# A Mamba-style mixer with experts: masked decay terms ahead of the squares, rows normalised in place, and one head group in another PSUM bank

### What does this kernel compute?

```python
z, xBC, dt = split(u @ W_in.T)                  # 1024, 1024 + 64 + 64, 8 columns
dt = softplus(dt + dt_bias)
x, B, C = split(silu(causal_conv(xBC, W_conv) + b_conv))   # 8 heads of 128, state of 64
A_dt = -exp(A_log) * dt
Y_diag = einsum('bclhn,bcshn,bhcls,bcshp->bclhp', C, B, exp(segsum(A_dt)), x * dt)
states = einsum('bclhn,bhcl,bclhp->bchpn', B, exp(A_last - A_cumsum), x * dt)   # carried from chunk to chunk
Y_off = einsum('bclhn,bchpn,bhcl->bclhp', C, states, exp(A_cumsum))
g = (Y_diag + Y_off + x * D) * silu(z)
x = x + (g * rsqrt(mean(g * g) + eps) * norm_w) @ W_out.T
normed = layernorm(x)                           # goes to the gates and to the experts
```

### Which lines change?

There are now two buffers AH (one for each chunk) and one AL. The terms AH[0], AL and AH[1] of block n + 1 are written by GpSimd between `keep` and `squares` of block n; the fourth, AL of the second chunk, is written at the start of block n + 1's turn, once the first two decay products have read AL. The last block is no longer an exception that uses uH and uL. Head group 1 writes LB[0] and not YB[1], group 2 writes YB[1] and group 3 YB[0], with the waits that go with it. XN is gone: ScalarE normalises X2 in place after the store of X2 to `out` has landed, the second store and the turn read X2, and X2 is loaded again after the turn. One staged piece of the output weights is loaded after the third gate piece has left the shared buffer.

```diff
--- before.py
+++ after.py
@@ -101,6 +101,7 @@
 
         bank = [ctx.enter_context(nc.psum_tensor(f"bank{k}", [P, 512], F32)) for k in range(8)]
         TP, IP, LB, YB = bank[0:2], bank[2:4], bank[4:6], bank[6:8]
+        HB = YB[0], LB[0], YB[1], YB[0]
 
         WH, WL = sb("WH", [P, DC, PROJ - HEADS], F32R), sb("WL", [P, DC, PROJ - HEADS], F32R)
         WD = sb("WD", [P, DC, 2 * HEADS], F32R)
@@ -132,9 +133,8 @@
         SM = sb("SM", [P, 4, P])
         SN = sb("SN", [P, 4, P])
         S = [[sb(f"S{b}", [P, 4, P]), SM] for b in range(2)]
-        AH, AL = sb("AH", [P, HEADS, P], F32R), sb("AL", [P, HEADS, P], F32R)
+        AH, AL = [sb(f"AH{q}", [P, HEADS, P], F32R) for q in range(Q)], sb("AL", [P, HEADS, P], F32R)
         X2 = sb("X2", [P, Q, DM])
-        XN = sb("XN", [P, Q, DM])
         XNT = M[:, 1, :, :].rearrange("p (c k) l -> p c (k l)", c=DC)
 
         DT = [sb(f"DT{b}", [P, Q * HEADS]) for b in range(2)]
@@ -161,7 +161,7 @@
         M_flat = M[:, :, :, :].rearrange("p q h l -> p (q h l)")
         stage_rest = M_flat[:, 0:DC * REST].rearrange("p (c n) -> p c n", c=DC)
         stage_x = [flat(t)[:, k * DI:(k + 1) * DI] for t in (XC[1], XD) for k in range(2)]
-        stage_z = [flat(SZ)[:, 0:DI], flat(SZ)[:, DI:2 * DI], flat(XN), M_flat[:, DC * REST:DC * REST + DI]]
+        stage_z = [flat(SZ)[:, 0:DI], flat(SZ)[:, DI:2 * DI], flat(X2), M_flat[:, DC * REST:DC * REST + DI]]
         stage_pack, stage_low = flat(SM)[0:LO + HEADS, :], SN[:, 2, :]
 
         stage_out = [flat(XC[1])[:, 0:2 * DM], flat(X2), flat(CD), BD[:, :, :, :].rearrange("p q h s -> p (q h s)")]
@@ -233,11 +233,9 @@
         def last(n):
             return known(n) and n == BLOCKS - 1
 
-        def terms(n, q):
-
-            if last(n) and q == 1:
-                return [flat(x).rearrange("p (h l) -> p h l", h=HEADS) for x in (uH, uL)]
-            return AH[:, :, :], AL[:, :, :]
+        def terms(q):
+
+            return (AH[q][:, :, :], AL[:, :, :])
 
 
         PR, SC, LS, HOT = (flat(XC[0])[:, k * NT * EXPERTS:(k + 1) * NT * EXPERTS].rearrange("p (t e) -> p t e", e=EXPERTS) for k in range(4))
@@ -282,10 +280,13 @@
                 sp.dma_start(stage_z[c], w_in[c * P:(c + 1) * P, 0:DI]).then_inc(d_wz[c], 16)
             sp.dma_start(stage_pack, table[0:LO + HEADS, C_PACK:C_PACK + 4 * P]).then_inc(d_late, 16)
             sp.dma_start(stage_low, table[:, C_LOW:C_LOW + P]).then_inc(d_late, 16)
-            sp.wait_ge(v_wx, 2)
-            for k in range(HEADS // 2):
+            def load_out(k):
                 sp.dma_start(stage_out[k].rearrange("p (h n) -> p h n", h=2), w_out[2 * k * P:2 * (k + 1) * P, :].rearrange("(h p) n -> p h n", p=P)
                              ).then_inc(d_late, 16)
+
+            sp.wait_ge(v_wx, 2)
+            for k in (0, 2, 3):
+                load_out(k)
 
             def load_x2(n, b):
 
@@ -293,18 +294,22 @@
                     sp.wait_ge(v_wo, 4)
                 at(sp, d_x2, n * 16)
                 at(sp, d_xn, n * 16)
+                at(sp, p_gt, n * 2)
                 sp.dma_start(X2[:, :, :], u_rows[bass.ds(rows(n, b), BT), :].rearrange("(q p) d -> p q d", p=P)).then_inc(d_r, 16)
 
             def store(n, b):
                 sp.wait_ge(v_out, (n + 1) * 2)
                 sp.dma_start(out_d[bass.ds(rows(n, b), BT), :].rearrange("(q p) d -> p q d", p=P), X2[:, :, :]).then_inc(d_x2, 16)
                 sp.wait_ge(a_xn2, (n + 1) * 2)
-                sp.dma_start(xn_d[bass.ds(rows(n, b), BT), :].rearrange("(q p) d -> p q d", p=P), XN[:, :, :]).then_inc(d_xn, 16)
+                sp.dma_start(xn_d[bass.ds(rows(n, b), BT), :].rearrange("(q p) d -> p q d", p=P), X2[:, :, :]).then_inc(d_xn, 16)
 
             def step(n, b):
                 front, back, end, more = parts(n, b)
                 if more and front:
                     load_u(n + 1, 1 - b)
+                if n == 0:
+                    sp.wait_ge(g_wz, 3)
+                    load_out(1)
                 if end:
                     store(n - 2, b)
                 if back:
@@ -323,18 +328,25 @@
         @block.gpsimd
         def _(pool):
 
-            def step(n, b):
+            def masked(n, b, q, low):
+                src = (A1L if low else A1H)[b]
+                pool.tensor_tensor(
+                    terms(q)[low],
+                    src[:, q * HEADS:(q + 1) * HEADS].bitcast(F32).rearrange("p (h o) -> p h o", o=1).to_broadcast([P, HEADS, P]),
+                    up.rearrange("p (o l) -> p o l", o=1).to_broadcast([P, HEADS, P]), ALU.mult).then_inc(g_a, 1)
+
+            def masks(n, b):
+
                 pool.wait_ge(v_dt, (n + 1) * 2)
-                for q in range(Q):
-                    if last(n) and q == 1:
-                        pool.wait_ge(p_piece, BLOCKS * NC)
-                    elif not (known(n) and n == 0 and q == 0):
-                        pool.wait_ge(p_seg, (n * Q + q) * 2)
-                    for part, src in zip(terms(n, q), (A1H[b], A1L[b])):
-                        pool.tensor_tensor(
-                            part,
-                            src[:, q * HEADS:(q + 1) * HEADS].bitcast(F32).rearrange("p (h o) -> p h o", o=1).to_broadcast([P, HEADS, P]),
-                            up.rearrange("p (o l) -> p o l", o=1).to_broadcast([P, HEADS, P]), ALU.mult).then_inc(g_a, 1)
+                at(pool, p_seg, n * 4)
+                masked(n, b, 0, 0)
+                masked(n, b, 0, 1)
+                masked(n, b, 1, 0)
+
+            def last_mask(n, b):
+                pool.wait_ge(p_seg, n * 4 + 2)
+                masked(n, b, 1, 1)
+
             def mix(n, s):
 
                 pool.wait_ge(a_l, n * 4 + s + 1)
@@ -361,10 +373,12 @@
                 pool.tensor_tensor(XC[b][:, pair(0)[0], :], XC[b][:, pair(0)[0], :], XC[b][:, pair(0)[1], :], ALU.add).then_inc(g_sq, 1)
 
             def both(n, b):
-                step(n, b)
+                last_mask(n, b)
                 for s in range(2 * Q):
                     mix(n, s)
                 keep(n, b)
+                if n + 1 < BLOCKS:
+                    masks(n + 1, 1 - b)
                 squares(n, b)
 
 
@@ -372,6 +386,7 @@
                 pool.wait_ge(a_wz, c + 1)
                 pool.tensor_tensor(WL[:, c, 0:DI], stage_z[c], WH[:, c, 0:DI].bitcast(F32), ALU.subtract).then_inc(g_wz, 1)
             pool.wait_ge(d_const, 16)
+            masks(0, 0)
             for n in range(BLOCKS):
                 both(n, n % 2)
 
@@ -459,7 +474,7 @@
                 for c in range(DC):
                     for q in range(Q):
                         mm = nc.tensor.transpose(TP[c // 2][:, (c % 2) * BT + q * P:(c % 2) * BT + (q + 1) * P],
-                                                 XN[:, q, c * P:(c + 1) * P], ident)
+                                                 X2[:, q, c * P:(c + 1) * P], ident)
                     if c % 2:
                         mm.then_inc(p_gt, 1)
 
@@ -502,7 +517,7 @@
                     pe.wait_ge(v_ece, n + 1)
                 else:
                     pe.wait_ge(a_l, n * 4 + s - 1)
-                high, low = (x[:, half * 4:half * 4 + 4, :].rearrange("p h l -> p (h l)") for x in terms(n, q))
+                high, low = (x[:, half * 4:half * 4 + 4, :].rearrange("p h l -> p (h l)") for x in terms(q))
                 nc.tensor.matmul(LB[half][:, :], lowR[:, :], high, start=True, stop=False)
                 nc.tensor.matmul(LB[half][:, :], lowR[:, :], low, start=False, stop=True).then_inc(p_seg, 1)
 
@@ -530,16 +545,22 @@
 
                 pe.wait_ge(g_m, (n + 1) * 4) if g == 0 else None
                 pe.wait_ge(v_cd, (n + 1) * 2) if g == 0 else None
-                if g < 2:
-                    pe.wait_ge(v_s, n * 8 + 4 * g + 4)
+
+
+                if g == 0:
+                    pe.wait_ge(v_s, n * 8 + 4)
+                elif g == 1:
+                    pe.wait_ge(a_l, n * 4 + 4)
+                elif g == 2:
+                    pe.wait_ge(v_s, n * 8 + 8)
                 else:
-                    pe.wait_ge(v_y, n * 4 + g - 1)
+                    pe.wait_ge(v_y, n * 4 + 1)
 
 
                 def within(first):
                     for k, h in enumerate(pair(g)):
                         for q in range(Q):
-                            mm = nc.tensor.matmul(YB[g % 2][:, k * BT + q * P:k * BT + (q + 1) * P], XD[:, q, h * P:(h + 1) * P], M[:, q, h, :],
+                            mm = nc.tensor.matmul(HB[g][:, k * BT + q * P:k * BT + (q + 1) * P], XD[:, q, h * P:(h + 1) * P], M[:, q, h, :],
                                                   start=first and k == 0 and q == 0, stop=not first and k == 1 and q == Q - 1)
                     return mm
 
@@ -547,7 +568,7 @@
                     for k, h in enumerate(pair(g)):
                         half = slice(64 * (h % 2), 64 * (h % 2) + 64)
                         for q in range(Q):
-                            mm = nc.tensor.matmul(YB[g % 2][:, k * BT + q * P:k * BT + (q + 1) * P], S[b][q][half, h // 2, :],
```

(11 more changed lines are left out.)

### What did one profiled run look like?

One profiled execution on the slowest core, in us unless ns is written; L12 is line 12 of the kernel. 1 busy time (PEld: TensorE's weight loads), 2 busy tenths in 40 slices (PEclk: granted clock), 3 DMA queues, 4 the chain that ended last, 5 costly groups with the idle time before them and its releaser, 6 DMA issues. The chain is left out here.

```text
span 1240.0 us, 20527 instructions
## 1 busy us (share of the span) xinstructions
PE 1085.5 (88%) x7476; PEld 963.8 (78%) x7476; DVE 910.1 (73%) x2178; ACT 578.1 (47%) x1325; POOL 445.6 (36%) x322
## 2 busy tenths in 40 slices
PE   5799999999999999999999999999999664597840
PEld 5688888898988988888888888989888553475530
DVE  7786969696969696969686868787877668586430
ACT  5644545454545454545454545454454223285430
POOL 2222323232323323231414141414140514777863
PEclk9899999999999999999999999999999685598775
DMA  8100111011111011010101020102010021399875
GB/s 258 35 1 25 44 35 36 35 35 35 35 35 36 35 35 43 27 52 18 54 16 65 5 69 2 69 1 69 1 53 1 35 96 35 110 221 205 160 102 66
DMA packets 42900, 70.89 MB, mean 57 GB/s; under 512 B 7866, under 2 KB 14778, under 8 KB 42786
## 3 DMA queue, kind: packets, MB, share of 16 engines
q1 hardware_dynamic: 33490, 48.17, 11.8%
q0 software_dynamic: 9312, 21.44, 9.3%
HBM read 42.20 MB, written 28.44 MB: 57 GB/s over the span
## 5 line engine op out<-in xcount | busy, mean ns | idle before, releaser
L387 PE MATMUL bank<-uL,WH 128*128 128x256 f32 x1088 | 327.5, 301 | 8.0 <-ACT XC L714 6.1
L387 PE MATMUL bank<-uH,WL 128*128 128x256 f32 x1088 | 310.5, 285 | 0.0
L387 PE MATMUL bank<-uH,WH 128*128 128x256 f32 x1088 | 310.0, 285 | 0.0
L387 PEld LDWEIGHTS bank<-uL,WH 128*128 128x128 f32 x1088 | 210.4, 193 | 24.9 <-ACT XC L714 11.3
L387 PEld LDWEIGHTS bank<-uH,WL 128*128 128x128 f32 x1088 | 210.3, 193 | 1.4
L387 PEld LDWEIGHTS bank<-uH,WH 128*128 128x128 f32 x1088 | 209.9, 193 | 0.0
L1012 DVE SCALAR_TENSOR_TENSOR XC<-RAW,CW,XC 128x256 f32<-128x256 f32 x384 | 181.5, 540 | 0.0
L730 ACT ACTIVATE SZ<-bank 128x256 f32<-128x256 f32 x128 | 47.2, 379 | 194.7 <-PE bank L387 194.7
L706 ACT COPY RAW<-bank 128x256 f32<-128x256 f32 x144 | 54.1, 376 | 179.2 <-DVE XC L1012 89.1
L350 POOL COPY S<-SN 128x512 f32<-128x512 f32 x16 | 9.8, 611 | 306.4 <-PE bank L550 306.4
L334 POOL TENSOR_TENSOR AH<-A1H,TAB 128x1024 fp32r<-128x1024 f32 x31 | 62.0, 2000 | 156.4 <-PE bank L507 143.8
(11 more groups left out here) (227 smaller groups left out, 2342.8 us busy)
## 6 DMA issues: line engine op xcount, KB each, us to landing
U<-u SPq DMA_DIRECT2D x16, 512.0 KB, 3.7
X<-u SPq DMA_DIRECT2D x16, 512.0 KB, 3.7
out<-X SPq DMA_DIRECT2D x16, 512.0 KB, 2.8
normed<-XN SPq DMA_DIRECT2D x16, 512.0 KB, 2.8
W<-w SPq DMA_DIRECT2D x12, 256.0 KB, 3.6
W<-w SPq DMA_DIRECT2D x24, 128.0 KB, 4.1
XC<-w_in SPq DMA_DIRECT2D x2, 512.0 KB, 6.3
XD<-w_in SPq DMA_DIRECT2D x2, 512.0 KB, 7.9
```

The source lines that it names most:

```text
L387: mm = nc.tensor.matmul(out, w[:, c, wcols], x[:, c, ucols], start=k == 0, stop=k == 3 * DC - 1)
```

### How fast was the old version?

| | before |
|---|---|
| median of 3 runs | 1239.3 us (1234.11 to 1241.57) |
| the profiled execution's own time, its span | 1241.84 us, 1240.0 us |
| TensorE busy (PE) | 1085.5 us (88%) |
| VectorE, ScalarE, GpSimd busy | 910.1, 578.1, 445.6 us |
| 150 to 1000 us: TensorE busy, granted clock | 825.31 of 850 us, 0.97 |
| 1000 to 1060 us: TensorE busy, granted clock | 30.57 of 60 us, 0.64 |
| store of X2 to out (512 KB), issue to landing | 2.8 us, median of 16 |
| load of X2 (512 KB), issue to landing | 3.7 us, median of 16 |

### What was predicted before the run?

TensorE was taken to bound the sixteen blocks. 1239.3 - 15.3 (SN wait) + 2 (last step) + 0.5 (start-up) = 1226.5, less 1 or 2 us of clock dips: 1225 us, 8 in 10 between 1213 and 1238.

### Did it help?

Run time went down by 1.1%.

The kernel took 1225.45 us (median of 4 runs, 1223.28 to 1226.94) against 1240.43 us (4 runs, 1234.11 to 1242.13) for the kernel before: a ratio of 0.9894, 95% interval 0.9854 to 0.9934 (the quotient of the two medians is 0.988). The profiled execution took 1225.46 us with a span of 1223.7 us.

A forecast was written before the change was run, and what follows sets the result against it.

The forecast's parts named there:

- The wait for SN goes, by the bank part.: Head groups: group 1 sent to a decay bank, read long before, so TensorE's wait of 1.03 us per block goes.
- Nothing behind the wait is near: 15 x 1.02 = -15.3 us.: Fifteen blocks: gate pieces' banks are free 1 to 2 us ahead, so the whole wait is won, -15.3 us.
- The masked terms move nothing; they fit into GpSimd's idle time.: Blocks: three masks of 2 us each fit GpSimd's idle time; squares still end before TensorE asks for them.
- A few dips may go: 1 or 2 us.: Behind TensorE's waits: a few stretches of low granted clock may go with the waits, 1 or 2 us.
- The last step: +2 us.: Last step: fourth term waits for two decay products, so products with M come about 2 us later, +2.
- Normalising in place costs nothing.: ScalarE's normalising: the store lands by 550.5, row factors are ready only about 2 us after 549.89, so 0.
- Start-up: 0 to 1 us.: Start-up: one output weight is loaded later, +0 to 1 us.
- The way to the other side: Every block: late store makes ScalarE hold back decays and M 1 to 2 us more than won; 1252 us.

The follow-up runs named there:

- Without the bank part the changed kernel: Changed kernel with head groups back in YB[0] and YB[1] in turn, with the waits of before; 1224.16 us, ratio 0.9894.
- the bank part alone: Kernel before with only head group 1 in LB[0], groups 2 and 3 in YB[1] and YB[0], with their waits; 1232.18 us, ratio 0.9956.

### Why the prediction came out as it did

The time was forecast to within a microsecond (1225 us, measured 1225.45), but that was luck: the sum behind it was wrong in most of its terms, and the errors cancelled.

The main cause of the measured gain is TensorE's clock. In each block TensorE had stood idle for 1.03 us in the head groups, until VectorE had read the states out of their bank into SN. In 9 of 13 blocks 3.4 us at half clock, 1.2 GHz and not 2.4, began 0.7 to 2.1 us after that wait: a dip. These blocks lasted 61.05 us, the others 59.82. After the change no block had a dip, and all last 59.76: 9 x 1.23 = 11.1 of the 16.3 us between the two profiled spans. With a wait of 1.46 us put back into the same place of the changed kernel, all 13 blocks had dips, and it took 1262.4 us. The other runs fit: the kernel before took 1233.9 to 1245.9 us in 12 runs, with a mean granted clock of 0.916 to 0.926, and 1230.6 us in the one run that had 0.931; the changed kernel had 0.930 to 0.933 and took 1223.3 to 1226.9 us. So about 5 us are left for everything else in the change (1230.6 - 1225.45), as between the two spans (16.3 - 11.1). That the runs differ by their number of dips is an inference. The Trainium skill, "TensorE: Matmul & The Clock Gate", Part 1, says that a gate lets through part of the clock pulses by how busy the engine has been of late; the trace agrees in so far as it has two levels, 0.50 and 1.00, and the dips in the blocks stand behind waits of TensorE. It does not show why 1.00 stayed behind the longer waits in another place.

Step by step:

- **"The wait for SN goes, by the bank part."** It went, but not by that. Without the bank part the changed kernel took 1224.2 us, with no wait for SN; the bank part alone took 1232.2 us, with a wait of 1.46 us in the next place and dips in 9 of 13 blocks. The wait ended because one of the two masks (GpSimd's writing of the masked terms AH and AL) beside VectorE's first convolution moved away: the convolution took 4.98 us and not 5.59, the copy behind it 0.16 and not 1.23, and SN was ready 1.7 us earlier. TensorE came about 0.7 us after it.
- **"Nothing behind the wait is near: 15 x 1.02 = -15.3 us."** This step failed. The next banks were said to be free 1 to 2 us ahead. Two hand-overs had less margin than the wait was long: the bank of a gate piece, which ScalarE empties into SZ (the gate, silu of z), was free 0.4 us before TensorE took it (34.73 and 35.15 us into the block), and the banks of the second turn, which VectorE empties into XD (x times dt), 0.7 us (48.96 and 49.63). With the bank part alone the first of them became a wait of 1.46 us. With the whole change the second did, of 1.8 us, and it gave back all that TensorE had won up to there, 2.1 us: a block without a dip went from 59.82 to 59.76 us, -0.8 us in all. Only in the last step with a front, where no such wait followed, was the time of the old wait kept: 58.61 us became 56.95.
- **"The masked terms move nothing; they fit into GpSimd's idle time."** This step failed. They fit, but VectorE was at work in that time, on operations that read SBUF. Beside the masks two of its operations took 1.71 and 2.38 us and not 0.69 each. With the same masks 3 us later on GpSimd, beside VectorE's reads of PSUM and its idle time, both took 0.69 us, the wait for XD was gone, a block took 57.68 us, and the kernel took 1194.4 us.
- **"A few dips may go: 1 or 2 us."** The mechanism was right and the size wrong: 11.1 us. The prediction had one dip and held that other waits had none behind them; 9 of 13 had. The mean clock of 0.97 over 850 us, some 25 us of lost clock, had pointed to more: 8 x 1.7 us of it were in the dips of the blocks, most of the rest in the last step. The term of 15.3 us was some 13 us too large (0.8 us in the 13 blocks, 1.7 in the last step with a front), this one and the next were 9.6 and 6.7 us too small, and that is why the sum came out.
- **"The last step: +2 us."** It was 4.7 us shorter. The fourth mask does come late, as foreseen: TensorE's wait for M (the decays times C B) grew from 1.91 to 2.98 us, and one of 0.6 us for the mask itself came. But before the change four masks, one after the other, ran beside the little operations with which VectorE makes the row factors ahead of the residual, and TensorE waited 6.7 us for what VectorE did next (ECP); after the change it waited 1.6 us. Three of the little operations took 1.8 us each (VectorE, then GpSimd, of the kernel before):

```profile
966.73 1.82 DVE L907 TENSOR_TENSOR RS<-RS 128x2 f32<-128x2 f32 x1
968.58 1.83 DVE L909 TENSOR_SCALAR RS<-RS 128x2 f32<-128x2 f32 x1
970.44 1.81 DVE L911 TENSOR_TENSOR RS<-RS 128x2 f32<-128x2 f32 x1
...
966.63 1.89 POOL L334 TENSOR_TENSOR AL<-A1L,TAB 128x1024 fp32r<-128x1024 f32 x1
968.48 1.89 POOL L334 TENSOR_TENSOR uH<-A1H,TAB 128x1024 fp32r<-128x1024 f32 x1
970.34 1.90 POOL L334 TENSOR_TENSOR uL<-A1L,TAB 128x1024 fp32r<-128x1024 f32 x1
```

  and of the kernel after:

```profile
955.48 0.16 DVE L931 TENSOR_TENSOR RS<-RS 128x2 f32<-128x2 f32 x1
955.67 0.17 DVE L933 TENSOR_SCALAR RS<-RS 128x2 f32<-128x2 f32 x1
955.87 0.16 DVE L935 TENSOR_TENSOR RS<-RS 128x2 f32<-128x2 f32 x1
```

  The bank part alone, with the masks where they were, also brought this step to 42.2 us, against 46.2 before and 41.4 after, though TensorE still waited 6.7 us for ECP. Its mean granted clock was 0.88 there, against 0.78 before and 0.84 after. So part of the gain is the clock; how much of the 4.7 us is which was not separated.
- **"Normalising in place costs nothing."** Right: ScalarE begins it 11.22 us into the block in both kernels. No run took it alone.
- **"Start-up: 0 to 1 us."** It was 2.5 us. It does not come with the bank part: the start-up took 118.1 us with that alone and 120.3 us with all but that (117.9 before, 120.4 after). One piece of the output weights is asked for at 31.5 us and not at 19.1, and TensorE waits 4.6 us for SZ and not 1.7; no run took the moved load alone, so the cause of this term stays open.
- **The way to the other side** (a late store holds up ScalarE, 1252 us) did not occur: the store landed in 2.8 us, the median in both kernels.

What was shown is that a wait in the head groups brings the dips, and that the masks' place sets the length of a block of the changed kernel. Why a wait of 1.8 us before the second turn brings no dip, in 13 of 13 blocks, while one of 1.0 us in the head groups does, is open. So is why the wait of 1.03 us brought a dip in nine blocks and none in four. What stands around the two places differs: TensorE came from the output projection, with matmuls of 512 columns, in the one place, and from the head groups, with matmuls of 128 columns, in the other.

### What carries over to other kernels?

Idle time of GpSimd is not free: before work is moved into it, look at what VectorE does in that stretch, and place GpSimd's reads of SBUF beside VectorE's reads of PSUM or its own waits. When a wait of the bounding engine is taken away, compare the arrival at every later hand-over with the time at which the other engine is ready, since the smallest of these margins, here 0.4 us, is all that can be won while the other engines stay as they are. Count the lost clock of a stretch (1 less the mean clock, times its length) before and after: a short wait repeated in each block can cost more through the clock than by itself, and a right total proves none of its terms.

### What did the runs show of the hardware that was not expected?

- A repeated wait of TensorE of 1.0 to 1.5 us in or just behind the head groups brought 3.4 us at half clock behind it in 9 of 13 blocks of two kernels and in all 13 of a third, at 1.2 to 1.5 us each; waits of 1.4 to 1.8 us in another place of the block brought none in 26 blocks of two kernels.
- VectorE operations of 0.16 us on 128x2 numbers took 1.8 us each beside GpSimd's masks, one mask for each; the one with a single tensor input (L909, TENSOR_SCALAR) did so too.
